# Cross-attention and mixture-of-experts block on one core: the paired value blocks filled by DMA through memory outside the chip

## The chip, the cores and the metric

The kernel runs on one core of a Trainium2 chip. The metric is the device time of one execution in microseconds (us); the median of several runs stands for a kernel. Everything runs in one launch.

## The reference

The inputs are x (4 batches x 1024 tokens x 256), a context of 77 keys per batch, and a mask of the valid keys.

```python
h = layernorm(x)
q, k, v = h @ wq + bq, ctx @ wk + bk, ctx @ wv + bv        # 16 heads of 16
scores = where(mask, -inf, q k^T / 4)                      # per head, 77 keys
x = x + (softmax(scores) v) @ wo + bo
h = layernorm(x)
x = x + shared_ffn(h) + sum over the top 2 of 8 experts of coef_e * expert_e(h)
```

Precision is kept by splitting: float32 operands go through TensorE as a high and a low part, and the values v as three bfloat16 parts.

## The kernel before, in words

Tokens are worked in eight groups (`NG = 8`) of 512, two groups to a batch. A step g of the attention (the inner function `step` of every engine) does for group g ten tiles of scores (n = 0 to 9, `C * NJ`), their exponentials, and then the products with the values; in between it does work for neighbouring groups: the row maxima of group g+1 (12 units, two or so at each n), the output projection of group g-1, normalisation of group g+2. The order on each engine is written out by hand, and semaphores tie the engines together.

**How heads are packed.** The 16 heads form two halves (c = 0, 1) of eight. In each half, tiles j = 0 to 3 hold two heads each: 64 keys of one head in partitions 0 to 63, 64 keys of the next in partitions 64 to 127. Tile j = 4 holds the remaining 13 keys of all eight heads (8 x 13 = 104 partitions). The values must lie in the same packing: for a pair, a block of 128 partitions in which the columns of one head are zero in the other head's partitions. These blocks are `vcur` for batch 0 (and later batch 3) and `vb` (in the trace `spare`) for batches 1 to 3. Per batch and half there are 16 blocks of 51 columns (three parts of 16 dimensions and a denominator column): eight for paired heads, eight for the remaining keys.

**How the blocks are made before.** `v_part` holds the values by key (77 partitions; in the trace it is part of `region`). In sixteen parts (batch x half x k), `values_of` on TensorE multiplies it by a selection matrix `sel_b` into a PSUM bank `ps_q`: for k = 0, the paired tiles, four matmuls of 102 columns; for k = 1, the remaining keys, one of 408 (L1349). `values_of` on VectorE multiplies the bank by the mask `vmask` into the block (L1209). `VALUE_PARTS` sets where: seven parts at n = 3 to 9 of step 0, five at n = 6 to 9 of step 1, four in step 2. Before the first product with the values (`values`, L1433), TensorE waits until the parts of that step are done (`vb_done`).

**SyncE's queue.** SyncE (SPq in the trace) issues nearly all transfers in program order. In step 0 and after, it has for each paired tile the three `qpair` transfers of the next half (L830: they wait for the score of the tile that used the buffer), then at the end of an even step the eight `kmax` transfers for the next batch (`load_kmax`, L814). Row maxima of step 1 (for group 2, `maxima_begin`, `kmax_in`) wait for all eight. `load_kpair` (L823) fetches key pairs for the next batch. Keys already take the way through memory outside the chip: `store` (L807) writes `kscr`, and `load_kpair` and `load_kmax` read it.

**GpSimd** (POOL) clears `v_part` and `kpair` at the start (L885, L889), then works on `norm(0)`, `keep_rest(0)`, `norm(1)` and so on.

```python
                for j in range(j0, j1):                                   # L1346, TensorE, one part
                    last = mm_(ps_q[k][...], sel_b[:, c, j * P:(j + 1) * P], v_part[...], start=True, stop=True)
...
                if g % 2 == 0 and g + 2 < NG:                             # L876, SyncE, end of a step
                    load_kmax(g // 2 + 1)
```

Of the kernel before, what the change touches and what calls it, by code (L numbers as in the profile page):

```python
# [21 lines left out]
P = 128  # L22
C = D // P
# [489 lines left out]
        self.sync, self.gpsimd, self.scalar, self.vector, self.tensor = sync, gpsimd, scalar, vector, tensor  # L513


def build(nc, a, out, kscr, xs, ys):
    ctx = ExitStack()
    with ctx:
        both = Both(nc, ctx)
        routing = Routing(nc, ctx, both)  # L520
        attend = attention(nc, a, kscr, both, routing, xs)
# [40 lines left out]
    sp.dma_start(both.raw[:, s, C, :], down).then_inc(both.w_in[s], 16)  # L562


def attention(nc, a, kscr, both, routing, xs):
# [5 lines left out]
    with ctx:  # L571
# [61 lines left out]
        pf = sb("pf", [P, NPF, GT])  # L633


        sel_b = early([KEYS, C, NJ * P], BF16)
        w_raw = early([P, 4, C, D])
        ctx_t = early([P, C, B * KEYS])
        kt = early([P, C, B, KEYS])
# [36 lines left out]
        kts_stored = sem("kts_stored")  # L676
        kmax_ready = sem("kmax_ready")
        kpair_zeroed = sem("kpair_zeroed")
        vb_mm = sem("vb_mm")
        vb_done = sem("vb_done")  # L680
        vcur_ready = sem("vcur_ready")
# [44 lines left out]

        VALUE_TILES = ((0, NP), (NP, NJ))
        VALUE_PARTS = {(0, j): (j - 3,) for j in range(3, C * NJ)}  # L730
        VALUE_PARTS.update({(1, 6): (7, 8), (1, 7): (9,), (1, 8): (10,), (1, 9): (11,)})
        VALUE_PARTS.update({(2, j): (12 + j - 6,) for j in range(6, C * NJ)})


        CLEAR_AT = {(2 + i // 2, 4 + 5 * (i % 2)): divmod(i, NPIECE) for i in range(2 * NPIECE)}
# [43 lines left out]
        def sync(sp):  # L779
# [24 lines left out]

            def store(part):

                sp.dma_start(kscr[:, part], f32(kts[:, part]).rearrange("p c b k -> p c (b k)")).then_inc(kts_stored, 16)  # L807

            def load_kmax(b):

# [6 lines left out]
            def load_kpair(b, c, r):  # L817

                for e in range(2):
# [2 lines left out]
                    rows = slice(HR * r + HD * e, HR * r + HD * (e + 1))  # L822
                    sp.dma_start(f32(kpair[rows, c, :, FULL * e:FULL * (e + 1)]), src).then_inc(kpair_in, 16)  # L823

            def load_qpair(g, c, j):

                sp.wait_ge(q_hi_ready, C * g + c + 1)
                sp.wait_ge(q_lo_ready, C * g + c + 1)
                for r, q in enumerate((q_hi, q_hi, q_lo)):
                    sp.dma_start(f32(qpair[HR * r:HR * (r + 1), j]), f32(q[HR * j:HR * (j + 1), g % 2, c])  # L830
                                 ).then_inc(qpair_in[j], 16)
# [6 lines left out]

            sp.wait_ge(kts_hi_ready, C)
            store(0)  # L840
            sp.wait_ge(kpair_zeroed, 1)
            sp.wait_ge(kts_stored, 16)
            for c in range(C):
                load_kpair(0, c, 0)
                load_kpair(0, c, 2)
# [1 line left out]
            store(1)  # L847
            for j in range(NP):
                load_qpair(0, 0, j)
            sp.wait_ge(kts_stored, 32)  # L850
            for c in range(C):
                load_kpair(0, c, 1)
            for g in range(2, NG):
# [2 lines left out]
            for g in range(NG):  # L856
                for n in range(C * NJ):
                    c, j = divmod(n, NJ)
                    if j < NP and g + c < NG:
                        sp.wait_ge(sc_filled, C * NJ * g + n + 1)  # L860
                        load_qpair(g + c, 1 - c, j)
                    if j == NP - 1 and g % 2 and g + 1 < NG:
                        for r in range(3):
                            load_kpair(g // 2 + 1, c, r)
                    if (g, n) in CLEAR_AT:
                        if CLEAR_AT[g, n] == (0, 0):
                            sp.wait_ge(both.zero_ready, 1)
# [12 lines left out]

        def gpsimd(pool):
# [7 lines left out]
            g_.memset(f32(kpair[:]), 0.0).then_inc(kpair_zeroed, 1)  # L889

            def norm(g):

# [10 lines left out]

            def keep_last_values():

                pool.wait_ge(vb_done, 4 * B)
# [21 lines left out]
                last.then_inc(v3_ready, 1)  # L928

            norm(0)  # L930
            pool.wait_ge(ksel_in, 16)
            pool.wait_ge(kts_lo_ready, 1)
            keep_rest(0)
# [10 lines left out]
            for step in range(NG):  # L944
                if step + 2 < NG:
                    norm(step + 2)
                exp_low(pool, step, by_pool(step)[0])
                exp_low(pool, step, by_pool(step)[1])
                if step + 2 < NG:
                    pool.wait_ge(mx_used, 3 * TG * (step + 1))  # L950
                    mask_rows(pool, step + 2, row_mask_ready)
                exp_low(pool, step, by_pool(step)[2])
                if step + 2 < NG:
                    biased(step + 2)
                if step == 2:
                    pool.wait_ge(kts_stored, 32)
                    pool.wait_ge(krest_ready, 2 * B)
                    pool.wait_ge(kmax_ready, C)
                    pool.wait_ge(vb_mm, 4 * B)
# [10 lines left out]
        def scalar(act):  # L970
            def copy(dst, src):
                return nc.scalar.activation(dst, src, ACT.Copy)  # L972
# [94 lines left out]
            values_first(0)  # L1067
            rows_high(1)
            values_first(1)
            copy(sel_b[:].rearrange("p c n -> p (c n)"), sel_raw[0:KEYS]).then_inc(consts_ready, 1)  # L1070
# [48 lines left out]
        def vector(dve):  # L1119
# [82 lines left out]

            def values_of(part):

                b, c, k = part // 4, part // 2 % 2, part % 2
                at = slice(k * HC, (k + 1) * HC)
                dve.wait_ge(vb_mm, part + 1)
                dst = vb[:, b - 1, c, at] if b else vcur[:, c, at]
                v_.tensor_tensor(dst.rearrange("p h k v -> p h (k v)"),  # L1209
                                 ps_q[k][:, 0:HC * 3 * VW].rearrange("p (h w) -> p h w", h=HC),  # L1210
                                 vmask[:, at].unsqueeze(2).to_broadcast([P, HC, 3 * VW]), ALU.mult
                                 ).then_inc(vb_done, 1)

# [90 lines left out]
        def tensor(pe):  # L1304
# [33 lines left out]

            def values_of(part):

                b, c, k = part // 4, part // 2 % 2, part % 2
                j0, j1 = VALUE_TILES[k]
                if part >= 2:

                    pe.wait_ge(vb_done, part - 1)
                for j in range(j0, j1):  # L1346
                    h0, nh = TILE_HEADS[j]
                    at, w0 = c * HC + h0, (BLOCK_AT[j] - k * HC) * 3 * VW
                    last = mm_(ps_q[k][:, w0:w0 + nh * 3 * VW], sel_b[:, c, j * P:(j + 1) * P],  # L1349
                               v_part[:, b, at:at + nh].rearrange("p h k v -> p (h k v)"), start=True, stop=True)  # L1350
                last.then_inc(vb_mm, 1)


# [125 lines left out]
            def step(g, u, scores_next=True, rows_next=True, project_next=True):  # L1479
# [762 lines left out]
```

## Time and profile before

| | |
|---|---|
| runs | 510.87, 509.62, 510.78 us; median 510.78 us |
| the profiled execution | 509.39 us, its span 507.6 us |
| mean granted TensorE clock in it | 0.957 of full speed |
| instructions | 11736 |
| attention, step 0 to the last value product | about 35 to 280 us of the span |

The profile is of one execution. Its "chain" view follows the work that ended last back from the end; "timeline" lists instructions by start and duration; "windows" gives busy time and granted TensorE clock in a stretch; an SPq row is the time in which SyncE issues a transfer, which lands later.

### The profile page before, as it was taken

How to read it: one execution, taken by the hardware profiler on the slowest of the kernel's cores; microseconds unless marked ns; L12 is line 12 of the kernel's file. 1: busy time of each engine (PE TensorE's matmuls, PEld its weight loads, DVE VectorE, ACT ScalarE, POOL GpSimd, SP SyncE). 2: the span in 40 equal slices, each digit the busy share in tenths (PEclk: the TensorE clock that was granted, in tenths of full speed). 3: DMA queues.
4: the chain of work that ended last, by engine and by line, in shares of the span. 5: the costliest groups of instructions: out<-in, count | busy, mean ns of one | idle time of the engine just before them, and what ended most of it. 6: DMA issues, size and time to landing. Idle time of an engine off the chain costs nothing.

```text
span 507.6 us, 11736 instructions
## 1 busy us (share of the span) xinstructions
PE 445.2 (88%) x4092; PEld 380.4 (75%) x4092; DVE 374.4 (74%) x943; ACT 275.8 (54%) x571; POOL 227.2 (45%) x267
## 2 busy tenths in 40 slices
PE   4977897989999999999669889689997998999993
PEld 2654875758687787877558778589997998888883
DVE  4779797888887887878675467876653577756887
ACT  4457384562766748474754465446564665554330
POOL 4726333235341422412147747006772377507771
PEclk9988998979999999999987999799998999999999
DMA  8465123153254635554221235227895698855543
GB/s 259 140 227 154 41 70 71 39 176 128 68 179 152 185 125 150 143 151 115 63 63 74 105 106 197 94 65 253 282 285 186 188 287 265 254 189 169 179 150 119
DMA packets 60975, 77.99 MB, mean 154 GB/s; under 512 B 14349, under 2 KB 42998, under 8 KB 60918
## 3 DMA queue, kind: packets, MB, share of 16 engines
q1 hardware_dynamic: 54773, 60.45, 38.9%
q0 software_dynamic: 6144, 16.79, 10.4%
q8 instruction: 35, 0.57, 0.5%
q14 instruction: 23, 0.18, 0.1%
HBM read 30.70 MB, written 33.92 MB: 127 GB/s over the span
## 4 chain that ended last, share of the span: by engine, by line
PE 48%; DVE 17%; ACT 11%; issue 9%; POOL 6%; DMA 5%; SPq 1%; ACTq 0%; DVEq 0%
PE ps_q L1433 11%; POOL rows_by_slot L301 6%; PE ps_q L1318 5%; PE ps_g L2161 5%; DMA region<-rows_by_slot 4%; PE ps_g L2059 3%; DVE p_lo L766 3%; DVE mx L1161 3%; PE ps_u L2059 3%; PE ps_y L2095 3%; ACT pf L1035 3%; PE ps_y L2186 2%; PE ps_r L2144 2%; ACT p_hi L1029 2%; PE ps_sc L1408 1%
## 5 line engine op out<-in xcount | busy, mean ns | idle before, releaser
L766 POOL TENSOR_TENSOR p_lo<-pf,p_hi 128x512 bf16<-128x512 f32 (+1 forms) x24 | 27.9, 1163 | 95.3 <-ACT pf L1035 95.3
L1029 ACT ACTIVATE p_hi<-ps_sc 128x512 f16<-128x512 f32 (+1 forms) x80 | 48.9, 612 | 37.6 <-PE ps_sc L1411 28.7
L2161 PE MATMUL ps_g<-wt,xt_hi 128*128 x312 | 66.2, 295 | 1.8 <-issue 0.9
L1161 DVE TENSOR_REDUCE mx<-ps_mx 128x6 f32<-128x462 f32 (+1 forms) x96 | 53.4, 578 | 10.9 <-PE ps_mx L1380 10.9
L766 DVE TENSOR_TENSOR p_lo<-pf,p_hi 128x512 bf16<-128x512 f32 (+1 forms) x56 | 42.5, 760 | 15.9 <-ACT pf L1035 15.4
L2161 PEld LDWEIGHTS ps_g<-wt,xt_hi 128*128 128x128 f32 x312 | 51.6, 192 | 2.3 <-issue 2.3
L1035 ACT ACTIVATE pf<-ps_sc 128x512 f32<-128x512 f32 (+1 forms) x80 | 49.3, 616 | 0.0
L1380 PE MATMUL ps_mx<-kmax,q_hi 128*128 128x308 f32 (+2 forms) x128 | 49.1, 444 | 0.0
L2161 PE MATMUL ps_g<-wt,xt_lo 128*128 x156 | 44.3, 284 | 0.0
L1961 DVE TENSOR_TENSOR xt_lo<-ps_r,xt_hi 128x512 fp32r<-128x512 f32 (+1 forms) x40 | 27.1, 677 | 22.7 <-ACT xt_hi L1756 22.4
L1745 POOL DMA_INDIRECT raw<-outs_by_slot,region x32 | 30.6, 955 | 28.8 <-DMA outs_by_slot<-yp 16.4
L1375 PE MATMUL ps_mx<-mbias,ident_b 128*128 128x462 bf16 (+1 forms) x96 | 35.4, 369 | 7.8 <-DVE mx L1161 7.7
L1745 POOL DMA_INDIRECT wt<-outs_by_slot,region x32 | 31.5, 984 | 22.5 <-DMA outs_by_slot<-yp 13.1
L1408 PE MATMUL ps_sc<-rhs_mm,sel_r 128*128 128x512 f32 (+1 forms) x80 | 37.6, 471 | 2.2 <-ACT rhs_mm L972 1.2
L301 POOL DMA_INDIRECT rows_by_slot<-region x32 | 32.3, 1009 | 14.4 <-issue 8.9
L2186 PE MATMUL ps_y<-wt,h_hi 128*128 x156 | 38.1, 306 | 0.3 <-DVE h_lo L1980 0.2
L972 ACT ACTIVATE rhs_mm<-ps_t 32x128 fp32r<-32x128 f32 x32 | 8.5, 267 | 50.5 <-PE ps_t L1399 50.2
L1375 PEld LDWEIGHTS ps_mx<-mbias,ident_b 128*128 128x128 bf16 x96 | 9.6, 100 | 34.2 <-DVE mx L1161 19.2
L1833 ACT ACTIVATE sg<-ps_g 128x256 f32<-128x256 f32 (+1 forms) x40 | 15.1, 378 | 33.6 <-PE ps_g L2161 33.5
L2095 PE MATMUL ps_y<-wt,h_hi 128*128 128x256 f32 x128 | 27.4, 296 | 6.8 <-DVE h_lo L1888 6.8
L2144 PE MATMUL ps_r<-ident,region 128*128 128x128 f32 x156 | 25.2, 286 | 6.5 <-DMA region<-rows_by_slot 6.0
L1433 PE MATMUL ps_q<-vcur,p_hi 128*128 128x34 bf16 (+1 forms) x480 | 27.7, 191 | 3.1 <-DVE spare L1209 2.6
(235 smaller groups left out, 1431.2 us busy)
## 6 DMA issues: line engine op xcount, KB each, us to landing
rows_by_slot<-raw SPq DMA_DIRECT2D x8, 1280.0 KB, 5.3
region<-rows_by_slot SPq DMA_DIRECT2D x38, 256.0 KB, 3.4
outs_by_slot<-yp SPq DMA_DIRECT2D x38, 256.0 KB, 3.4
qpair<-q_hi SPq DMA_DIRECT2D x128, 64.0 KB, 2.0
x_res<-x_d SPq DMA_DIRECT2D x8, 512.0 KB, 6.0
qpair<-q_lo SPq DMA_DIRECT2D x64, 64.0 KB, 2.0
out_d<-x_res SPq DMA_DIRECT2D x7, 512.0 KB, 3.5
raw<-eg_d SPq DMA_DIRECT2D x8, 128.0 KB, 2.1
```

The lines of the kernel that those rows point to most:

```text
L301: self.nc.gpsimd.indirect_dma_start(xs[c], bass.IndirectOffsetOnAxis(ap=self.posi[c][:, at, k:k + 1], axis=0), self.norm_row(t), None).the ...
L766: engine.tensor_tensor(p_lo[0:rows, j], pf[0:rows, j % NPF], p_hi[0:rows, j], ALU.subtract).then_inc(done, 1)
L1029: nc.scalar.activation(p_hi[0:rows, j], ps_sc[j % 2][0:rows], ACT.Exp)
L1035: nc.scalar.activation(pf[0:rows, j % NPF], ps_sc[j % 2][0:rows], ACT.Exp).then_inc(pf_ready, 1)
L1161: v_.tensor_reduce(mx[:, i, h0:h1], ps_mx[n % 2][:, 0:(h1 - h0) * KEYS].rearrange("p (h k) -> p h k", k=KEYS), AX.X, ALU.max).then_inc(mx_ ...
L1375: mm_(bank[:, 0:(h1 - h0) * KEYS], ident_b[:], mbias[:, u, i].unsqueeze(1).to_broadcast([P, h1 - h0, KEYS]), start=True, stop=True)
L1380: last = mm_(bank[:, (lo - h0) * KEYS:(hi - h0) * KEYS], q_hi[:, u, c, i * P:(i + 1) * P], kmax[:, c, (lo - c * HC) * KEYS:(hi - c * HC) * ...
L1408: mm_(dst, sel_r[:, c, at], rhs_mm[:, u], start=True, stop=False)
L1433: last = mm_(dst, p[0:rows, n, t * P:(t + 1) * P], held[0:rows, c, BLOCK_AT[j]:BLOCK_AT[j] + nh, part, :], start=(n == 0 and i == 0), stop ...
L1745: nc.gpsimd.indirect_dma_start(dst[:, k], None, ys[c], bass.IndirectOffsetOnAxis(ap=routing.posi[c][:, at, k:k + 1], axis=0)).then_inc(lan ...
L2161: last = mm_(ps_g[b][:, t * 2 * DE:(t + 1) * 2 * DE], x[:, b, t, k], wt[:, bass.ds(e, 1), w + k].rearrange("p o d -> p (o d)"), start=(j = ...
L2186: last = mm_(ps_y[b][:, t], h[:, b, t * P:(t + 1) * P], wt[:, bass.ds(e, 1), w].rearrange("p o d -> p (o d)"), start=(j == 0), stop=(j == 2))
```

## The change

The paired blocks are no longer made by TensorE and VectorE. GpSimd clears the paired half of `vcur` and `vb` after `norm(0)`. At n = 4 of step 0, SyncE writes `v_part` to a new buffer `vscr` outside the chip (77 keys x 4 batches x 16 heads x 51 bfloat16). At n = 6, 7, 8 and 9 it reads back batch 0, 1, 2 and 3: four transfers each (half c x even or odd head e), every one of 64 partitions x 4 heads x 51 bfloat16, which is 256 runs of 102 bytes. The remaining keys stay with TensorE and VectorE: eight parts (batch x half) of one matmul and one multiplication each, two in step 0 (n = 4, 6), two in step 1 (n = 6, 8), four in step 2. The selection matrix `sel_b` keeps the columns of tile 4 alone, and its conversion on ScalarE shrinks from 1280 columns to 256. TensorE waits for `vcur_in` before the value products of step 0 and for `vb_in` before those of step 2.

```diff
-        VALUE_PARTS = {(0, j): (j - 3,) for j in range(3, C * NJ)}
-        VALUE_PARTS.update({(1, 6): (7, 8), (1, 7): (9,), (1, 8): (10,), (1, 9): (11,)})
-        VALUE_PARTS.update({(2, j): (12 + j - 6,) for j in range(6, C * NJ)})
+        VALUE_PARTS = {(0, 4): (0,), (0, 6): (1,), (1, 6): (2,), (1, 8): (3,),
+                       (2, 6): (4,), (2, 7): (5,), (2, 8): (6,), (2, 9): (7,)}
+        PARTS_BY = (2, 4, 8)
...
+            def load_values(b):
+
+                dst = vcur if b == 0 else vb[:, b - 1]
+                for c in range(C):
+                    for e in range(2):
+                        key = REST * (1 - e)
+                        rows = slice(FULL * e, FULL * (e + 1))
+                        sp.dma_start(dst[rows, c, e:HC:2].rearrange("p j k v -> p j (k v)"),
+                                     vscr[key:key + FULL, b, c * HC + e:(c + 1) * HC:2]
+                                     ).then_inc(vb_in if b else vcur_in, 16)
...
+                    if (g, n) == (0, 4):
+                        sp.wait_ge(v3_ready, 2)
+                        sp.dma_start(vscr, v_part[:, :, 0:HEADS].rearrange("p b h k v -> p b h (k v)")).then_inc(kv_stored, 16)
+                    if g == 0 and n >= 6:
+                        sp.wait_ge(kv_stored, 48)
+                        sp.wait_ge(zeroed, 7)
+                        load_values(n - 6)
...
             norm(0)
+            g_.memset(vcur[:, :, 0:HC], 0.0).then_inc(zeroed, 1)
+            g_.memset(vb[:, :, :, 0:HC], 0.0).then_inc(zeroed, 1)
             pool.wait_ge(ksel_in, 16)
...
-                for j in range(j0, j1):
-                    h0, nh = TILE_HEADS[j]
-                    at, w0 = c * HC + h0, (BLOCK_AT[j] - k * HC) * 3 * VW
-                    last = mm_(ps_q[k][:, w0:w0 + nh * 3 * VW], sel_b[:, c, j * P:(j + 1) * P],
-                               v_part[:, b, at:at + nh].rearrange("p h k v -> p (h k v)"), start=True, stop=True)
+                at = c * HC
+                last = mm_(ps_q[c][:, 0:HC * 3 * VW], sel_b[:, c], v_part[:, b, at:at + HC].rearrange("p h k v -> p (h k v)"),
+                           start=True, stop=True)
...
                 if g < 3:
-                    pe.wait_ge(vb_done, VALUE_PARTS[g, C * NJ - 1][-1] + 1)
+                    pe.wait_ge(vb_done, PARTS_BY[g])
+                if g == 0:
+                    pe.wait_ge(vcur_in, 16 * 2 * C)
+                if g == 2:
+                    pe.wait_ge(vb_in, 16 * 2 * C * (B - 1))
```

SyncE in step 0, from the `qpair` transfers of tile n = 3 to the `kmax` transfers. Before:

```order
L830 DMA qpair<-q_hi 32x512 x2
L830 DMA qpair<-q_lo 32x512
L830 DMA qpair<-q_hi 32x512 x2
L830 DMA qpair<-q_lo 32x512
...
L814 DMA kmax<-k_parts 16x2x77 x8
```

With the change, from the write of `vscr` at n = 4 to the same place:

```order
L878 DMA v_parts<-region 308x1x816
...
L841 DMA qpair<-q_hi 32x512 x2
L841 DMA qpair<-q_lo 32x512
L832 DMA vcur<-v_parts 64x4x51 x4
L841 DMA qpair<-q_hi 32x512 x2
L841 DMA qpair<-q_lo 32x512
L832 DMA spare<-v_parts 64x4x51 x4
L841 DMA qpair<-q_hi 32x512 x2
L841 DMA qpair<-q_lo 32x512
L832 DMA spare<-v_parts 64x4x51 x8
L814 DMA kmax<-k_parts 16x2x77 x8
```

Seventeen transfers now stand ahead of `kmax`, and four of them ahead of two `qpair` groups of step 1.

TensorE in step 0 around tile n = 4 (scores into `ps_sc`, maxima into `ps_mx`, value parts into `ps_q`). Before:

```order
L1349 MATMUL ps_q<-region 128x102 x4
L1408 MATMUL ps_sc<-rhs_mm,sel_r 104x512
L1414 MATMUL ps_sc<-q_hi,krest 104x512
L1415 MATMUL ps_sc<-q_hi,krest 104x512
L1416 MATMUL ps_sc<-q_lo,krest 104x512
L1375 MATMUL ps_mx<-mbias,ident_b 128x462
L1380 MATMUL ps_mx<-kmax,q_hi 128x154
L1380 MATMUL ps_mx<-kmax,q_hi 128x308
L1375 MATMUL ps_mx<-mbias,ident_b 128x308
L1380 MATMUL ps_mx<-kmax,q_hi 128x308
L1349 MATMUL ps_q<-region 128x408
```

With the change:

```order
L1426 MATMUL ps_sc<-rhs_mm,sel_r 104x512
L1432 MATMUL ps_sc<-q_hi,krest 104x512
L1433 MATMUL ps_sc<-q_hi,krest 104x512
L1434 MATMUL ps_sc<-q_lo,krest 104x512
L1393 MATMUL ps_mx<-mbias,ident_b 128x462
L1398 MATMUL ps_mx<-kmax,q_hi 128x154
L1398 MATMUL ps_mx<-kmax,q_hi 128x308
L1393 MATMUL ps_mx<-mbias,ident_b 128x308
L1398 MATMUL ps_mx<-kmax,q_hi 128x308
L1367 MATMUL ps_q<-region 128x408
```

The four 102-column matmuls ahead of the scores are gone; the 408-column one stays.

## Rows read from the trace of the kernel before

**Rows 1.** The page: busy time of each engine over the span.
```profile
PE 445.2 (88%) x4092; PEld 380.4 (75%) x4092; DVE 374.4 (74%) x943; ACT 275.8 (54%) x571; POOL 227.2 (45%) x267
```

**Rows 2.** The chain that ended last, 28 to 130 us: start, duration, what.
```profile
47.76 0.49 DVE vcur L1209
...
54.28 0.50 DVE spare L1209
54.83 6.83 PE ps_q L1433 x200
...
80.22 0.36 PE ps_q L1349
...
85.34 0.50 DVE spare L1209
85.89 6.83 PE ps_q L1433 x200
...
109.39 0.52 PE ps_q L1349 x4
...
114.33 0.37 PE ps_q L1349 x4
```

**Rows 3.** Timeline of SyncE's queue, 0 to 80 us: start, duration of the issue.
```profile
4.59 0.43 SPq L795 DMA_DIRECT2D mk_raw<-mask_tok_d  x1
5.07 0.85 SPq L796 DMA_DIRECT2D mt_raw<-mask_key_d  x1
...
16.28 3.62 SPq L823 DMA_DIRECT2D kpair<-k_parts  x8
...
43.65 0.59 SPq L830 DMA_DIRECT2D qpair<-q_lo  x1
45.87 1.14 SPq L830 DMA_DIRECT2D qpair<-q_hi  x2
...
49.25 0.58 SPq L830 DMA_DIRECT2D qpair<-q_lo  x1
...
53.68 4.82 SPq L814 DMA_DIRECT2D kmax<-k_parts  x8
```

**Rows 4.** Timeline of TensorE: end of step 0, then scores and first maxima of step 1.
```profile
52.41 1.05 PE L1311 MATMUL ps_t<-ident,o 128*128 128x128 f32 x8
...
64.36 0.39 PE L1408 MATMUL ps_sc<-rhs_mm,sel_r 128*128 128x512 f32 x1
...
66.17 0.37 PE L1375 MATMUL ps_mx<-mbias,ident_b 128*128 128x462 bf16 x1
```

**Rows 5.** Timelines: last exponential of step 0 (ACT), first maxima read in step 1 (DVE).
```profile
52.60 0.59 ACT L1035 ACTIVATE pf<-ps_sc 104x512 f32<-104x512 f32 x1
...
67.47 1.17 DVE L1161 TENSOR_REDUCE mx<-ps_mx 128x6 f32<-128x462 f32 x2
```

**Rows 6.** View of the tile kpair: from issue to landing, its transfers by DMA (L823).
```profile
DMA to landing us min/median/max: 1.7/1.8/3.1
```

**Rows 7.** View of line L807: from issue to landing, the two stores of the keys.
```profile
DMA to landing us min/median/max: 2.3/3.2/4.2
```

**Rows 8.** DMA queue, 16 to 20 us: packets, MB, share of 16 engines.
```profile
q1 hardware_dynamic: 480, 0.10, 16.0%
```

**Rows 9.** Windows, TensorE: stretch, us, busy (x instructions), granted clock, DMA share, GB/s.
```profile
37.90:40.40 2.50, 0.03 (x1) 1.00 1.07 381
40.65:44.30 3.65, 3.65 (x15) 0.53 0.61 139
...
77.97:82.15 4.18, 4.18 (x20) 0.59 0.44 107
```

**Rows 10.** Timeline of POOL, 0 to 75 us: start, duration.
```profile
0.90 2.98 POOL L885 MEMSET region<- 77x3468 bf16 x1
...
7.59 0.20 POOL L896 TENSOR_TENSOR nmr<-negm,rstd 128x4 f32<-128x4 f32 x1
15.47 1.06 POOL L918 TENSOR_TENSOR krest<-region,ksel 128x208 fp32r<-128x208 f32 x2 [7.68 <-DVE region L1231]
```

More of the change, by code:

```diff
@@ L513, in __init__, with build @@
         self.sync, self.gpsimd, self.scalar, self.vector, self.tensor = sync, gpsimd, scalar, vector, tensor
-def build(nc, a, out, kscr, xs, ys):
+def build(nc, a, out, kscr, vscr, xs, ys):
     ctx = ExitStack()
@@ L520, in build @@
         routing = Routing(nc, ctx, both)
-        attend = attention(nc, a, kscr, both, routing, xs)
+        attend = attention(nc, a, kscr, vscr, both, routing, xs)
         feed = feed_forward(nc, a, out, both, routing, xs, ys)
@@ L562, in load_network, with attention @@
     sp.dma_start(both.raw[:, s, C, :], down).then_inc(both.w_in[s], 16)
-def attention(nc, a, kscr, both, routing, xs):
+def attention(nc, a, kscr, vscr, both, routing, xs):
     x_res, ident, pow_e, hold, xnt_hi, xnt_lo = both.x_res, both.ident, both.pow_e, both.hold, both.xnt_hi, both.xnt_lo
@@ L633, in attention @@
         pf = sb("pf", [P, NPF, GT])
-        sel_b = early([KEYS, C, NJ * P], BF16)
+        sel_b = early([KEYS, C, P], BF16)
         w_raw = early([P, 4, C, D])
@@ L675, in attention @@
         kts_lo_ready = sem("kts_lo_ready")
-        kts_stored = sem("kts_stored")
+        kv_stored = sem("kv_stored")
         kmax_ready = sem("kmax_ready")
-        kpair_zeroed = sem("kpair_zeroed")
+        vcur_in = sem("vcur_in")
+        vb_in = sem("vb_in")
         vb_mm = sem("vb_mm")
@@ L725, in rows_at @@
             return 0 if g == NG else g * TG
-        VALUE_TILES = ((0, NP), (NP, NJ))
-        VALUE_PARTS = {(0, j): (j - 3,) for j in range(3, C * NJ)}
-        VALUE_PARTS.update({(1, 6): (7, 8), (1, 7): (9,), (1, 8): (10,), (1, 9): (11,)})
-        VALUE_PARTS.update({(2, j): (12 + j - 6,) for j in range(6, C * NJ)})
+        VALUE_PARTS = {(0, 4): (0,), (0, 6): (1,), (1, 6): (2,), (1, 8): (3,),
+                       (2, 6): (4,), (2, 7): (5,), (2, 8): (6,), (2, 9): (7,)}
+        PARTS_BY = (2, 4, 8)
         CLEAR_AT = {(2 + i // 2, 4 + 5 * (i % 2)): divmod(i, NPIECE) for i in range(2 * NPIECE)}
@@ L805, in store @@
             def store(part):
-                sp.dma_start(kscr[:, part], f32(kts[:, part]).rearrange("p c b k -> p c (b k)")).then_inc(kts_stored, 16)
+                sp.dma_start(kscr[:, part], f32(kts[:, part]).rearrange("p c b k -> p c (b k)")).then_inc(kv_stored, 16)
             def load_kmax(b):
@@ L840, in sync @@
             store(0)
-            sp.wait_ge(kpair_zeroed, 1)
-            sp.wait_ge(kts_stored, 16)
+            sp.wait_ge(zeroed, 5)
+            sp.wait_ge(kv_stored, 16)
             for c in range(C):
@@ L849, in sync @@
                 load_qpair(0, 0, j)
-            sp.wait_ge(kts_stored, 32)
+            sp.wait_ge(kv_stored, 32)
             for c in range(C):
@@ L888, in gpsimd @@
             g_.memset(v_part[:, :, 0:HEADS, 0, HD:], 1.0).then_inc(zeroed, 1)
-            g_.memset(f32(kpair[:]), 0.0).then_inc(kpair_zeroed, 1)
+            g_.memset(f32(kpair[:]), 0.0).then_inc(zeroed, 1)
             def norm(g):
@@ L904, in keep_last_values @@
             def keep_last_values():
-                pool.wait_ge(vb_done, 4 * B)
+                pool.wait_ge(vb_done, C * B)
+                pool.wait_ge(vb_in, 16 * 2 * C * (B - 1))
                 pool.wait_ge(pv_filled, TG * 2)
@@ L955, in gpsimd @@
                 if step == 2:
-                    pool.wait_ge(kts_stored, 32)
+                    pool.wait_ge(kv_stored, 48)
                     pool.wait_ge(krest_ready, 2 * B)
                     pool.wait_ge(kmax_ready, C)
-                    pool.wait_ge(vb_mm, 4 * B)
+                    pool.wait_ge(vb_mm, C * B)
                     pool.wait_ge(w_lo_ready, 2)
@@ L1069, in scalar @@
             values_first(1)
-            copy(sel_b[:].rearrange("p c n -> p (c n)"), sel_raw[0:KEYS]).then_inc(consts_ready, 1)
+            copy(sel_b[:], sel_raw[0:KEYS].rearrange("p (c n) -> p c n", c=C)[:, :, NP * P:]).then_inc(consts_ready, 1)
             act.wait_ge(project_in, 32)
@@ L1203, in values_of @@
             def values_of(part):
-                b, c, k = part // 4, part // 2 % 2, part % 2
-                at = slice(k * HC, (k + 1) * HC)
+                b, c = divmod(part, C)
+                at = slice(HC, 2 * HC)
                 dve.wait_ge(vb_mm, part + 1)
@@ L1209, in values_of @@
                 v_.tensor_tensor(dst.rearrange("p h k v -> p h (k v)"),
-                                 ps_q[k][:, 0:HC * 3 * VW].rearrange("p (h w) -> p h w", h=HC),
+                                 ps_q[c][:, 0:HC * 3 * VW].rearrange("p (h w) -> p h w", h=HC),
                                  vmask[:, at].unsqueeze(2).to_broadcast([P, HC, 3 * VW]), ALU.mult
@@ L1339, in values_of @@
             def values_of(part):
-                b, c, k = part // 4, part // 2 % 2, part % 2
-                j0, j1 = VALUE_TILES[k]
+                b, c = divmod(part, C)
                 if part >= 2:
                     pe.wait_ge(vb_done, part - 1)
-                for j in range(j0, j1):
-                    h0, nh = TILE_HEADS[j]
-                    at, w0 = c * HC + h0, (BLOCK_AT[j] - k * HC) * 3 * VW
-                    last = mm_(ps_q[k][:, w0:w0 + nh * 3 * VW], sel_b[:, c, j * P:(j + 1) * P],
-                               v_part[:, b, at:at + nh].rearrange("p h k v -> p (h k v)"), start=True, stop=True)
+                at = c * HC
+                last = mm_(ps_q[c][:, 0:HC * 3 * VW], sel_b[:, c], v_part[:, b, at:at + HC].rearrange("p h k v -> p (h k v)"),
+                           start=True, stop=True)
                 last.then_inc(vb_mm, 1)
@@ L2235 @@
     out = nc.dram_tensor("out_d", (B, S, D), F32, kind="ExternalOutput").ap()
+    vscr = nc.dram_tensor("v_parts", (KEYS, B, HEADS, 3 * VW), BF16, kind="Internal").ap()
     kscr = nc.dram_tensor("k_parts", (P, 2, C, B * KEYS), F32, kind="Internal").ap()
@@ L2238 @@
     ys = [nc.dram_tensor(f"outs_by_slot{h}", (n * P, D), F32, kind="Internal").ap() for h, n in enumerate(USED)]
-    build(nc, aps, out, kscr, xs, ys)
+    build(nc, aps, out, kscr, vscr, xs, ys)
     r = _run(nc, [{n + "_d": v for n, v in arrays.items()}], core_ids=[0])
```

## The prediction

> **What bounds the kernel now.** I read the page first. TensorE is busy 88% of the span and VectorE 74% [rows 1]: neither is free in the attention, but the shares say nothing of the first three steps, which are all the change touches. So I read the chain through them. In steps 0 and 1 the blocks' multiplications on VectorE (0.49 us each) stand in the chain in front of the value products: five of them in step 0, the first at 47.76, the last ending at 54.78, whereupon the 200 value matmuls start at 54.83 [rows 2]. In step 1 it is a TensorE part (0.36) and a last multiplication (0.50) before the products at 85.89; in step 2 two groups of four narrow matmuls (0.52, 0.37) [rows 2]. That is what the change can take away. Then I read SyncE's queue, where it adds. From 43.65 to 58.5 that queue issues nearly without a pause: two `qpair` groups between 45.87 and 49.83, two more, and eight `kmax` transfers from 53.68, in 4.82 us [rows 3]. The first maxima of step 1, which need all eight, start at 66.17 [rows 4]. A last transfer issued at about 58 and taking 1.8 us to land [rows 6] is there at about 60: some 6 us of slack. Whether the change fits into these 6 us is the question.
>
> **Step 0, what goes.** Seven parts on VectorE become two, and four narrow matmuls of each k = 0 part go. Of the five multiplications in the chain one stays (n = 6) and a matmul group ahead of it goes, so I take off 5 x 0.49 = 2.45 less what little the remaining part costs, and put TensorE's readiness for the value products at 54.83 - 2.4 = 52.4. Can another engine stop it there? ScalarE's last exponential ends at 53.19 [rows 5], but it waits for scores that come earlier too; the transposes that now end at 53.46 [rows 4] move with them. So 52.4 unless the new wait is later.
>
> **Step 0, what comes.** TensorE now waits for `vcur`. SyncE has a gap between 44.24 and 45.87 [rows 3], which takes the write of `vscr`. The two stores of the keys, 308 KB each, took 2.3 and 4.2 us to land [rows 7]; the write of the values is 1.6 times as large, so 3 to 5 us, landed between 47.5 and 49.5. Batch 0 is read after the `qpair` group of n = 6, which now ends at 49.83 [rows 3] and, with scores half a microsecond earlier, at about 49.2: the write is hidden behind that group. For the issue of one read the nearest row is `kpair`, also from memory outside the chip into strips: eight in 3.62 us, 0.45 each [rows 3]. Four take 49.2 to 51.0, the last issued at 50.55 and landed 1.8 us later [rows 6], at 52.4, or 52.8 with some delay between them. So the value products start at 52.8, 2.0 earlier, and step 1's scores at 64.36 [rows 4] - 2.0 = 62.4.
>
> **Do small runs cost more on the engines?** 480 packets of up to 256 bytes took 16% of 16 engines for 4 us [rows 8]: 0.16 x 16 x 4 / 480 = 21 ns each. A read has 256 runs plus some 32 completions, 18 per engine, so 0.4 us: just under the 0.45 of its issue. The queue of SyncE is the bound, not the engines.
>
> **Step 1, what comes.** In order, each `qpair` group costing 1.14 + 0.04 + 0.59 and a gap, 1.87 [rows 3]: group n = 7 to 52.9, four reads to 54.7, group n = 8 to 56.6, eight reads to 60.2, `kmax` in 4.82 to 65.0 [rows 3]. That 4.82 is not 8 x 0.45 = 3.6: one of the eight took a microsecond longer. For the seventeen extra transfers I add 0.6 for such a long issue. The last `kmax` is issued at 65.2 and lands at 67.0. The maxima of step 1 would want it at 66.17 - 2.0 = 64.2. **So TensorE stands still for 2.8 us, and the maxima start 0.8 later than before**; all that step 0 gained is gone. Queued behind that wait on TensorE are the scores from n = 2 on, the output projection, and with them ScalarE and VectorE; VectorE used to take the first maxima at 67.47 [rows 5], 0.7 after they were there, so it feels less than TensorE.
>
> Standing still has a second price. After 2.5 us without work (37.9 to 40.4) the granted clock was 0.53 for 3.65 us, after the idle before 77.6 it was 0.59 for 4.18 us [rows 9]. At full clock the first stretch would have taken 3.65 x 0.53 = 1.9, so 1.7 us is lost on TensorE. The 0.7 of VectorE and its own work cover part; I charge 0.7, between nothing and 1.7, nearer to neither.
>
> The delayed `qpair` groups of step 1 do no harm: those of n = 7 and 8 are issued by 56.6 for scores after 62.4; those of the second half are issued from 65.2 on, some 7 us before their scores. `kpair` for the next batch comes a step ahead of its use.
>
> **Steps 1 and 2, what goes.** Three of five parts in step 1: 0.36 + 0.50 from the chain [rows 2] and about 0.1 for a group of four matmuls merged, 1.0. In step 2 the count on VectorE stays four; four matmuls become one twice, 0.2 of 0.52 + 0.37 [rows 2].
>
> **Edits costing nothing.** The two clears on POOL: 816 and 2448 bfloat16 columns at 2.98 us per 3468 [rows 10] are 0.7 and 2.1 us, after a row that ends at 7.79, with the next one at 15.47 [rows 10] waiting for VectorE. If that cover were gone they would delay `keep_rest`, at most 2.8. The smaller `sel_b` copy is off the chain; the wait for `vb` comes 30 us after its reads.
>
> **Sum.** Maxima of step 1 later +0.8, clock +0.7, parts of step 1 -1.0, step 2 -0.2: +0.3. Step 0's 2.0 is not in it because the `kmax` wait sets the time anew. Against the profiled execution, 509.39, that is 509.7. The median of the runs is 510.78, 1.4 above it; on that scale I forecast **511.1**.
>
> **Rival A, the queue holds (faster).** `kmax` is issued in time: the reads take less than 0.45 and no long issue falls among them, so that it lands by about 64.5 and TensorE hardly waits. Then -2.0 - 1.0 - 0.2 = -3.2: 507.6. For it: without any long issue (0.6 of mine and 1.2 in the 4.82) the last `kmax` lands 1.8 earlier, at 65.2, a wait of one microsecond. Against it: that long issue is in the row of `kmax` itself [rows 3]. SyncE spends 0.45 on an issue whose packets take the engines 0.4 [rows 3, 8]. Here the Trainium skill speaks otherwise: DMA: Bandwidth & Descriptors, section Issuing engines are not separate DMA queues, calls the time to issue usually small relative to the transfer itself. By that rule the sixteen reads would hardly lengthen the queue, and the sum would be this rival's; the trace does not agree, with issue as long as the engines' work. Chance 0.2.
>
> **Rival B, the reads are dearer to issue (slower).** A read has 256 runs, `kpair` 64. The mask transfer of 616 runs took 0.85 to issue, though the one before it, of 1024 runs, took 0.43 [rows 3]. These are the ends. If a read takes 0.65, the sixteen add 3.2 us: `vcur` lands 0.8 later and `kmax` at 70.2, another 3.2 on the maxima: 514.3. It decides from about 0.55 per read, where the loss exceeds 1.5. For it: the 0.85 and `qpair`'s own 0.59. Against it: `kpair` comes from the same kind of memory. Chance 0.25.
>
> **Rival C, little changes place.** If the `vscr` write lands late (4.2 x 1.6 = 6.7, at 51.0), `vcur` comes near 54.6 and step 0 gains nothing, while the wait for `kmax`, then issued 1.8 later, keeps its length: 511.1 + 1.8 = 512.9. Chance 0.1, half of it counted as no change and half as slower.
>
> **How the numbers follow.** 0.3% is 1.5 us, about what a measurement of this kernel tells from no change: faster is below 509.3, slower above 512.3. The forecast has 0.45, A 0.2, B 0.25, C 0.1. No change is 0.45 + 0.05, slower 0.25 + 0.05. So faster 0.2, same 0.5, slower 0.3. The forecast's own range, with the clock free or at its full 1.7 and the long issue there or not, is 509.5 to 512.8; to hold 8 in 10 it reaches to A and B: 507.8 to 514.4.
>
> **What would show it.** Right: no multiplication of a paired block in steps 0 to 2; value products of step 0 near 52.8, released by a DMA; `kmax` issued to about 65.6; TensorE idle just before the first maxima of step 1, released by the DMA of `kmax`; a granted clock near 0.5 after that. Wrong: reads issued in clearly more or less than 0.45; no idle before those maxima (A); value products after 54 (C); or a difference that first appears after step 2, where nothing of mine acts.

## The result, and the profile after

The changed kernel takes 515.0 us (median of 17 runs, 510.35 to 526.12), the kernel before, run beside it, 510.07 us (17 runs, 507.38 to 514.29). The ratio is 1.0067, with a 95% interval of 1.0036 to 1.0098: **slower by 0.67%**, some 3.4 us. (The ratio leaves out the five executions of the changed kernel that took over 1.5% longer than its fastest; the medians hold them all.) The profiled execution took 512.81 us, its span 510.9 us, at a mean granted clock of 0.946.

The page's busy times answer to [rows 1]: TensorE and VectorE did what the change says, 32 matmuls and eight multiplications fewer, and that tells nothing of the time.

```profile
PE 446.1 (87%) x4060; PEld 382.2 (75%) x4060; DVE 370.7 (73%) x935; ACT 274.8 (54%) x571; POOL 230.0 (45%) x269
```

SyncE's queue after (start, duration of the issue; compare [rows 3]):

```profile
46.04 0.98 SPq L878 DMA_DIRECT2D v_parts<-region  x1
...
50.30 1.14 SPq L841 DMA_DIRECT2D qpair<-q_hi  x2
51.49 0.58 SPq L841 DMA_DIRECT2D qpair<-q_lo  x1
52.18 2.66 SPq L832 DMA_DIRECT2D vcur<-v_parts  x4
54.95 1.20 SPq L841 DMA_DIRECT2D qpair<-q_hi  x2
...
56.88 3.06 SPq L832 DMA_DIRECT2D spare<-v_parts  x4
60.04 1.20 SPq L841 DMA_DIRECT2D qpair<-q_hi  x2
...
61.97 5.48 SPq L832 DMA_DIRECT2D spare<-v_parts  x8
67.49 3.87 SPq L814 DMA_DIRECT2D kmax<-k_parts  x8
```

The sixteen reads hold the queue for 2.66 + 3.06 + 5.48 = 11.20 us, and `kmax`, issued from 53.68 on before, is issued from 67.49 on. The line's own view (shortest/median/longest issue in ns; then the landing):

```profile
L832 SPq DMA_DIRECT2D spare<-v_parts x12: 573/622/1059, 56.9 to 66.8; - x12
L832 SPq DMA_DIRECT2D vcur<-v_parts x4: 616/617/682, 52.2 to 54.2; - x4
...
DMA to landing us min/median/max: 2.2/2.4/2.8
```

TensorE's waits in 35 to 64 us (line, releaser: us in total, times, longest); the second is the wait for `vcur`, for which the view knows no releaser:

```profile
PE ps_mx L1393 <- DVE mx L1182: 3.4, 3, 2.5
PE ps_q L1451 <- issue: 1.9, 1, 1.9
```

and in 60 to 95 us:

```profile
PE ps_mx L1393 <- DMA kmax<-k_parts: 5.0, 1, 5.0
PE ps_q L1367 <- DVE x_res L1210: 1.8, 1, 1.8
```

TensorE's timeline (compare [rows 4]): transposes at the end of step 0, first scores and first maxima of step 1.

```profile
53.72 1.03 PE L1332 MATMUL ps_t<-ident,o 128*128 128x128 f32 x8
...
66.14 0.39 PE L1426 MATMUL ps_sc<-rhs_mm,sel_r 128*128 128x512 f32 x1
...
73.05 0.55 PE L1393 MATMUL ps_mx<-mbias,ident_b 128*128 128x462 bf16 x1 [4.95 <-DMA kmax<-k_parts]
```

The transposes are through at 54.75, yet the value products start at 56.61. Maxima that followed the scores by 1.81 us follow them now by 6.91. Around that idle time the windows (TensorE busy, granted clock, DMA share, GB/s) show a low clock, as after the idle stretches of [rows 9]: 0.51 from 70.00 to 73.05, while TensorE still stood, and 0.50, the lower of its two levels (1.2 and 2.4 GHz), up to 76.20. From 76.40 to 86.80 it is 0.98, and then low a second time, just ahead of the value products:

```profile
73.05:76.20 3.15, 3.15 (x10) 0.50 0.42 104
...
87.00:90.60 3.60, 3.60 (x11) 0.53 0.40 95
...
73.05:85.60 12.55, 10.80 (x55) 0.85 0.34 81
85.60:91.78 6.18, 6.16 (x27) 0.72 0.36 88
```

Measured from the first scores of one step to those of the next (rows `ps_sc<-rhs_mm,sel_r` of TensorE's timeline, in us), in profiled executions:

| | step 0 | step 1 | step 2 | sum | rest of the span after it |
|---|---|---|---|---|---|
| before | 29.13 | 31.30 | 32.57 | 93.00 | 379.4 |
| before, a second profile | 29.06 | 31.12 | 31.36 | 91.54 | 383.6 |
| changed | 28.78 | 35.17 | 29.95 | 93.90 | 379.6 |
| rest of the reads behind `kmax` | 29.58 | 30.44 | 31.16 | 91.18 | 379.0 |
| rest of the reads after step 1 | 29.95 | 27.82 | 32.19 | 89.96 | 379.6 |
| ... and write and first reads early | 26.86 | 28.13 | 29.97 | 84.96 | 380.5 |
| the same, a second profile | 26.84 | 27.84 | 29.95 | 84.63 | 387.4 |
| ... and `kmax` before n = 8 | 26.84 | 27.84 | 30.89 | 85.57 | 378.9 |

Against the two profiles of before, step 1 lost 3.9 to 4.1 us, step 2 won 1.4 to 2.6, step 0 won next to nothing. The start of step 0 (37.36 against 35.23) differs between executions by itself, as the experiments show, and so does the rest of the span.

### The profile page after: what moved, and what is told of

Same layout as the page of the kernel before. It is cut to its first block and busy times, and to the rows that moved or that the text cites. A ratio compares the mean times of both kernels' runs of the same rounds, so it can differ in the third digit from the quotient of the medians.

```text
span 510.9 us, 11688 instructions
## 1 busy us (share of the span) xinstructions
PE 446.1 (87%) x4060; PEld 382.2 (75%) x4060; DVE 370.7 (73%) x935; ACT 274.8 (54%) x571; POOL 230.0 (45%) x269
## 3 DMA queue, kind: packets, MB, share of 16 engines
HBM read 31.12 MB, written 34.43 MB: 128 GB/s over the span
## 5 line engine op out<-in xcount | busy, mean ns | idle before, releaser
L1993 DVE TENSOR_TENSOR hid<-sg,ps_g 128x256 f32<-128x256 f32 (+1 forms) x40 | 16.5, 413 | 19.3 <-ACT sg L1855 19.3
L2183 PEld LDWEIGHTS ps_g<-wt,xt_lo 128*128 128x128 f32 x156 | 30.1, 193 | 0.0
```

The source lines that it names most:

```text
L2183: last = mm_(ps_g[b][:, t * 2 * DE:(t + 1) * 2 * DE], x[:, b, t, k], wt[:, bass.ds(e, 1), w + k].rearrange("p o d -> p (o d)"), start=(j = ...
```

## The experiments

The expectations call the runs e1 to e10, and the headings give these names. My theory after this result: the issue of the reads on SyncE's queue is the whole loss, by way of `vcur` in step 0 and `kmax` in step 1. Rivals: the clears on GpSimd delay the start, small runs load the DMA engines, or the blocks' transfers lose more than the parts ever cost.

**1 (e1). `kmax` first.** The reads of batches 1 to 3 are issued behind `kmax`.

```diff
-                    if g == 0 and n >= 6:
+                    if (g, n) == (0, 6):
...
-                        load_values(n - 6)
+                        load_values(0)
...
                     load_kmax(g // 2 + 1)
+                if g == 0:
+                    for b in range(1, B):
+                        load_values(b)
```

> The changed kernel with the twelve reads for batches 1 to 3 moved behind the eight kmax transfers; only the four reads for batch 0 stay ahead of them. Queue theory (the loss is kmax issued late): kmax goes out from about 57 us instead of 67.5, lands by about 63, the 5.0 us of idle before the first maxima of step 1 is gone or under 1 us, and the time falls 4 to 6 us below the changed kernel, to 1 to 3 us below the kernel before. Rival, the clears on POOL delay everything before step 0 by 2 us: the time falls by 3 us at most and stays at or above the kernel before. Rival, the loss is the wait for vcur in step 0 (1.9 us): no change against the changed kernel beyond 1 us.

511.23 us against 511.61; ratio 0.9997 (0.9964 to 1.003). The timeline of SyncE and TensorE's waits of this run, 38 to 100 us:

```profile
54.55 2.67 SPq L832 DMA_DIRECT2D vcur<-v_parts  x4
...
61.11 5.57 SPq L814 DMA_DIRECT2D kmax<-k_parts  x8
66.72 7.90 SPq L832 DMA_DIRECT2D spare<-v_parts  x12
```

```profile
PE ps_q L1454 <- issue: 2.7, 1, 2.7
PE ps_q L1370 <- DVE x_res L1213: 1.8, 1, 1.8
PE ps_sc L1429 <- DMA kpair<-k_parts: 1.6, 1, 1.6
PE ps_sc L1432 <- DMA qpair<-q_lo: 0.3, 1, 0.3
```

The `kmax` wait is gone and the loss with it. The 1 to 3 us below the kernel before that I had expected did not come: 7.9 us of issues do not vanish by standing later, now `kpair` is late by 1.6 and `qpair` by 0.3, and the wait for `vcur` stays.

**2 (e2). No transfers at all.** Neither write nor reads; GpSimd fills the blocks with 1 instead of 0.

```diff
-                        sp.dma_start(vscr, ...).then_inc(kv_stored, 16)
...
-                        load_values(n - 6)
...
-                    pe.wait_ge(vcur_in, 16 * 2 * C)
...
-                    pe.wait_ge(vb_in, 16 * 2 * C * (B - 1))
+                    pe.wait_ge(zeroed, 7)
```

> The changed kernel without the write of the values and without the sixteen reads: the paired blocks stay filled with the constant 1, so the attention's values are wrong and the routing with them. It shows what is gained by taking the paired parts off TensorE and VectorE when nothing is added to the queue. Queue theory: no wait for vcur, kmax at about 60 us, 3 us faster than the kernel before (about 507). If the removed parts were worth little (ScalarE sets step 0), it is within 1 us of the kernel before. If the clears on POOL cost 2 us before step 0, it gains 1 us at most.

504.25 us; ratio 0.983 (0.9773 to 0.9888). That is 8.7 us, more than twice the 3.2 that I had worked out for the parts. Its steps 0 to 2 take 86.14 us, 5.4 and 6.9 less than the two profiles of before. What lies behind them is not comparable, since other values go into the routing; but the gain of the removed parts, taken alone, was clearly undersized. `kmax` is issued 19.0 us after step 0's first scores here (53.00 - 33.97), in the kernel before 18.5, in the changed one 30.1. The clears on GpSimd stayed in, so they are not what costs the time.

**3, 4, 5 (e3, e4, e7). The price of an issue, by itself.** To the kernel before, at the same four places, sixteen reads are added that nobody uses. They differ in shape: 64 partitions x 4 runs of 100 bytes; 64 partitions x one run of 400 bytes; 16 partitions x 16 runs of 100 bytes. (GpSimd waits in step 2 until they have landed.)

```diff
+                    if g == 0 and n >= 6:
+                        load_dummy(n - 6)
```

> The kernel before, its computation unchanged, with sixteen reads nobody uses at the places where the change has its own (64 partitions x 4 runs of 100 bytes, from memory outside the chip into a free strip of region). It has the queue's cost without any of the gain. Queue theory: 0.66 us per read, kmax issued 10 us later and landed near 72, 5 us of idle before the first maxima of step 1, 4 to 6 us slower than the kernel before. The rivals (clears, wait for vcur) say no slower than 0.5 us.

> The same as e3, but each read is one run of 400 bytes per partition: the same bytes and partitions, 64 runs instead of 256. If the price of an issue goes with the number of runs, a read costs 0.45 us like kpair, kmax is 3.4 us earlier than in e3 and the loss is 2 to 3 us less. If it goes with partitions or bytes, the read costs 0.66 us and the time is that of e3.

> The kernel before with sixteen unused reads as in e3, each of 256 runs of 100 bytes, but 16 partitions x 16 runs, the partitions of kpair, in place of 64 x 4. e3 and e4 showed 0.66 and 0.63 us per read with 256 and 64 runs on 64 partitions. If the price of an issue goes with partitions, it is 0.45 here as in kpair and kmax, kmax goes out 3 us earlier than in e3, and the loss is about half. If neither partitions nor runs set it, it is 0.66 and the time that of e3.

Measured: 517.73 us, ratio 1.0122 (1.0071 to 1.0173); 518.37, ratio 1.0141 (1.0089 to 1.0193); 513.55, ratio 1.0024 (0.9985 to 1.0063). The view of the line that issues them, of the three runs in this order (shortest/median/longest in ns), each with `kmax` behind them in SyncE's timeline:

```profile
L833 SPq DMA_DIRECT2D region<-c_sel_d x16: 616/617/1228, 50.1 to 64.9; - x16
...
65.61 3.86 SPq L816 DMA_DIRECT2D kmax<-k_parts  x8
```

```profile
L833 SPq DMA_DIRECT2D region<-c_sel_d x16: 587/597/1358, 51.8 to 66.6; - x16
...
67.20 3.85 SPq L816 DMA_DIRECT2D kmax<-k_parts  x8
```

```profile
L834 SPq DMA_DIRECT2D region<-c_sel_d x16: 447/468/1577, 51.0 to 64.1; - x16
...
64.61 3.71 SPq L816 DMA_DIRECT2D kmax<-k_parts  x8
```

Sixteen unused reads over 64 partitions, with all else of the kernel before in place, cost 1.2 to 1.4%. One run per partition instead of four changes the issue from 617 to 597 ns and leaves the cost within the noise, so small runs as such are out as the cause. 16 partitions instead of 64, with as many runs, bring the issue down to 468 ns. Among these three shapes the price goes with the partitions and hardly with the runs, which is why `kpair`, 16 partitions, was the wrong row to take it from. It is no rule for every shape: the mask transfer `mk_raw` of [rows 3] covers 128 partitions and took 0.43 us to issue.

TensorE waited 4.4, 2.4 and 2.7 us for `kmax`. What the lower price is worth in the total stays open. In e7 `kmax` goes out 28.4 us after step 0's first scores, against 30.2 in e3 and 28.8 in e4; I had expected 3 us less than in e3, but one issue took 1.58. The profile of e7, of the slowest of its ten executions (515.70 us), has nearly the same steps 0 to 2 as that of e4 (95.24 and 95.40 us), though by the ratios e7 is 1.2% the faster.

These kernels have no clears on GpSimd, and their step 0 starts at 35.44, 38.42 and 36.21; the second of the experiments, with the clears, starts it at 33.97. So the later start in the changed kernel's profile is not the clears' doing.

**6 (e5). The remaining reads after step 1.** As in the first experiment, but at the end of step 1.

```diff
-                if g == 0:
+                if g == 1:
                     for b in range(1, B):
                         load_values(b)
```

> The changed kernel with the twelve reads for batches 1 to 3 at the end of step 1, after the last kpair transfers, where the queue has nothing to issue for some 9 us; batch 0 stays at n = 6 of step 0. In e1 these reads stood between kmax and step 1's qpair groups and TensorE waited 1.6 us for kpair and 0.3 for qpair. Queue theory: kmax issued from about 24 us after the start of step 0, no wait for kmax, kpair or qpair; the wait for vcur in step 0 (1.9 to 2.7 us) stays. From the first scores of step 0 to those of step 3 about 90 us (before 93.0, changed 93.9), 1.5 to 3 us faster than the kernel before. If the queue's place does not matter beyond kmax, it is e1's time, no different from before.

509.09 us against 511.99; ratio 0.9946 (0.991 to 0.9983): faster than the kernel before. Step 1 is down to 27.82 us, 3.3 to 3.5 less than before, with no wait for `kmax`, `kpair` or `qpair`. What is left is the wait for `vcur`, in 35 to 64 us:

```profile
PE ps_q L1454 <- issue: 3.3, 1, 3.3
```

**7 (e6). Write and first reads early.** In addition to the sixth, the write is issued at n = 3, ahead of that tile's `qpair` group, and batch 0 is read at n = 4, where the queue has a gap.

```diff
+                    if (g, n) == (0, 3):
+                        sp.wait_ge(v3_ready, 2)
+                        sp.dma_start(vscr, ...).then_inc(kv_stored, 16)
                     c, j = divmod(n, NJ)
...
-                    if (g, n) == (0, 4):
-                        sp.wait_ge(v3_ready, 2)
-                        sp.dma_start(vscr, ...).then_inc(kv_stored, 16)
-                    if (g, n) == (0, 6):
+                    if (g, n) == (0, 4):
                         sp.wait_ge(kv_stored, 48)
```

> e5 with the write of the values at n = 3 ahead of that tile's qpair group, and the four reads of batch 0 at n = 4, ahead of the qpair groups of the next step. Queue theory: vcur has landed before TensorE is ready for the value products, the wait for it (1.9 to 2.7 us in the changed kernel and e1) is gone, and the time falls another 1 to 2 us, 3 to 5 us below the kernel before; kmax is as late as in e5. If the write takes longer to land than the 4 us allowed, the queue stands still at n = 4 and the wait stays. If step 0 is held by ScalarE or VectorE as before, the gain over e5 is under 0.5 us.

505.19 us against 511.99; ratio 0.9863 (0.9815 to 0.9911). **This beats both kernels.** SyncE's timeline, and what is left of waits for transfers in 62 to 121 us:

```profile
42.63 0.99 SPq L871 DMA_DIRECT2D v_parts<-region  x1
...
47.49 2.66 SPq L832 DMA_DIRECT2D vcur<-v_parts  x4
...
59.31 4.39 SPq L814 DMA_DIRECT2D kmax<-k_parts  x8
...
85.74 8.29 SPq L832 DMA_DIRECT2D spare<-v_parts  x12
```

```profile
PE ps_mx L1396 <- DMA kmax<-k_parts: 0.8, 1, 0.8
```

The first read follows the write's issue after 4.9 us, 1.1 us after the transfer ahead of it in the queue; it waits there for the write alone, the clears being long done, so that is the write's whole way (4.7 us in the second profile). Step 0 is 2.3 us shorter than before. The total is 7.0 us below the kernel before by the ratio, more than the 3 to 5 that I had expected; part of it is step 2, 2.2 us shorter than in the sixth although nothing was moved there (see below).

**8 (e8). `kmax` before the last `qpair` group.** On top of the seventh.

```diff
+                    if (g, n) == (0, 8):
+                        load_kmax(1)
...
-                if g % 2 == 0 and g + 2 < NG:
+                if g % 2 == 0 and g + 2 < NG and g > 0:
```

> As the version with the early write, but the eight kmax transfers of step 0 stand ahead of the last qpair group (n = 8), one group of 1.87 us earlier. Queue theory: the remaining kmax wait of 0.8 us goes (maxima of step 1 follow its scores by 1.8 us, as in the kernel before), step 1 starts and ends about 0.8 us earlier, the total is 0.5 to 1 us below the early-write version's 505.2, and no wait for qpair comes in step 1. Rival (the start of step 1 has spare time on VectorE): no change, within 0.5 us.

506.91 us against 511.4; ratio 0.9877 (0.9823 to 0.9931). The wait is gone, step 1 is 0.3 us shorter than in the profile with the wait, but the total cannot be told from the seventh's. The second profile of the seventh kernel, further down, lists no such wait either: its `kmax` is issued 22.6 us after step 0's first scores instead of 23.6, without the long issue (2.14 us for two `qpair` transfers, elsewhere some 1.16) that the first profile has ahead of it. The gain that I had expected did not show; in this profile step 2 took 0.9 us longer than in the seventh's.

**9, 10 (e9, e10). The seventh kernel and the kernel before, each once more, for a second profile.**

> The early-write version once more, unchanged, for a second profile. If the granted clock of 1.00 through steps 1 and 2 belongs to its order of work, the profile shows it again, and step 3's scores come about 85 us after step 0's; if it was chance, stretches near 0.6 to 0.8 come back in step 1's end or step 2's end, and step 3 comes 88 to 92 us after step 0.

> The kernel before once more, unchanged, for a second profile. If its low-clock stretches (0.79 ahead of step 1's value products, 0.65 ahead of step 2's) belong to its order of work, they are there again and step 3's scores come about 93 us after step 0's; if they were chance, they lie elsewhere and step 3 comes several us earlier or later.

These ask whether the large gain of steps 1 and 2 is luck of the clock. Windows of TensorE at the end of step 1 up to its value products, in the second profile of before:

```profile
77.50:85.60 8.10, 7.06 (x36) 0.79 0.40 98
...
78.10:82.30 4.20, 4.20 (x17) 0.60 0.43 106
```

and in the second profile of the seventh kernel:

```profile
76.00:81.66 5.66, 4.78 (x28) 1.00 0.37 91
```

The kernel before has its low clock at the same place again (0.60, and 0.59 in [rows 9]), the seventh again has 1.00. Steps 0 to 2 take 84.63 us against 84.96, and in before 91.54 against 93.00. All six profiles without the paired parts and without a long wait for `kmax` (e1, e2, e5, e6, e8, e9) have 1.00 throughout step 1, so in step 1 the difference belongs to the kernels.

In step 2 it does so only in part. Here is the whole step in the second profile of before, in the second of the seventh kernel and in that of the eighth, which does the same work in it as the seventh:

```profile
95.37:126.73 31.36, 27.42 (x317) 0.95 0.45 137
```

```profile
91.26:121.21 29.95, 25.66 (x310) 1.00 0.52 150
```

```profile
94.29:125.18 30.89, 26.68 (x310) 0.94 0.52 146
```

The low stretch of before lies at the same place in both profiles, but lasts 6.6 us in the first (109.00 to 115.60, 0.51) and 3.2 in the second (109.80 to 113.00, 0.50). At a clock of 0.94 to 0.95 step 2 takes 31.13 to 31.36 us with the paired parts (e10, e3, e4, e7) and 30.87 to 31.16 without them (e1, e2, e8): some 0.3 us. At 1.00 it takes 29.95 to 29.97 (changed, e6, e9). So about 1 us of step 2's gain is clock, which e1, e2 and e8, with the same work in step 2, did not have in their profiles. (The 32.19 of e5, at 0.95, hold an idle time of 1.05 us amid the value products, for which the profile shows no releaser.)

The one time of the seventh's second profile, 510.46, is long behind these steps: its span after them is 387.4 us, where the other profiles in the table have 378.9 to 383.6. Why is not shown.

## Why the prediction was right or wrong, point by point

On the scale of 510.78 the time is 514.2, just within the range (the plain median, 515.0, lies above it). But "no change" was given the largest chance, and it was Rival B that came: reads dearer to issue, 514.3 predicted, 514.2 by the measured ratio. That the two agree to 0.1 us is in part luck: the profiles show a larger loss and a larger gain than that rival has, as worked out below.

**The step that failed: 0.45 us for the issue of one read**, taken from `kpair`. It measured 0.62, with the longest 1.06: sixteen took 11.20 us instead of 7.2 plus 0.6. They landed 2.4 us after it, not 1.8, which adds to the wait for `vcur`. The rival had its place and its price (0.65) right, but no rule behind it: of the two mask transfers that it named, the one over 77 partitions took 0.85 to issue and the one over 128 took 0.43. It got 0.25 because I weighed by the kind of memory and by runs, and runs hardly count in e3 and e4. Rival A leaned on the Trainium skill, DMA: Bandwidth & Descriptors, section Issuing engines are not separate DMA queues, by which the time to issue is usually small beside the transfer. The traces here disagree: an issue took 0.62 us, a quarter of the 2.4 us in which the transfer landed, and sixteen unused ones cost 1.2%.

**Step 0: readiness right, `vcur` late.** I put TensorE's readiness at 52.4. With the early reads the value products start 17.20 us after step 0's first scores, which is 35.23 + 17.20 = 52.4 on the scale of before. In the changed kernel they start 19.25 after them, 0.35 less than before instead of 2.0, after a wait of 1.9. Three things hold `vcur`. The reads begin at 52.18, 14.8 us after the step's start where I had foreseen 14.0: the `qpair` group of n = 5 went out only 0.2 us earlier within the step than before, and that of n = 6 went out 0.5 us after the queue was free (50.30), though its scores had ended at 48.63; the profile does not show for what. Four reads take 2.66 us instead of 1.8. And the last lands 2.4 us after its issue instead of 1.8. That the write hides behind that group was right: it took 4.9 us in the seventh kernel (predicted 3 to 5), so Rival C did not come.

**Step 1: the right mechanism, mis-sized.** The wait for `kmax`, predicted at 2.8, was 5.0, chiefly by the same error of the issue price. The maxima then came 5.1 later relative to the scores. The low clock behind it came as described, 0.50 from 73.05 to 76.20, and the second one, from 87.00 to 90.60, follows the wait for `x_res`, as in the kernel before. From first maxima to step 2's scores the changed kernel took 101.31 - 73.05 = 28.26 us, the seventh kernel's second profile, with 1.00 throughout, 91.26 - 65.24 = 26.02: 2.2 us, which I put down to both stretches of low clock together (over step 1 TensorE is busy for 28.45 us in the one and 25.39 in the other, with 309 and 308 instructions). Against the kernel before, which has the second stretch too, that part of step 1 is 1.1 to 1.2 us shorter (29.49 and 29.32). My sum had 0.3 for it, 1.0 of parts less 0.7 of clock.

**Steps 1 and 2: the removed parts were worth more than 1.2.** From first maxima to value products before took 19.55 (second profile), the seventh kernel 81.66 - 65.24 = 16.42: 3.1 us where I had 1.0. The low stretch of 4.20 us at 0.60 would be 2.5 at full clock, so 1.7 of the 3.1 is clock. I had that stretch among my rows [rows 9] and read it only as the price of standing still; I did not ask whether it would go if the parts went. The other 1.4 is work. Here I had misread the chain: in step 1 it has one more multiplication, which I left out. With it my 1.0 would have been 1.5, which fits, though no run took that multiplication out by itself.

```profile
83.86 0.49 DVE spare L1209
```

In step 2 the gain was 1.4 to 2.6 where I had 0.2. For the work 0.2 was about right (some 0.3 at the like clock); the rest is clock.

So the changed kernel is the sum of a gain and a loss, both larger than I thought. In the terms of my sum, against the two profiles of before: the maxima of step 1 come 4.8 us later, where I had 0.8 and Rival B 4.0; from there to step 2's scores it is 1.1 to 1.2 shorter, where both have 0.3; step 2 is 1.4 to 2.6 shorter, where both have 0.2. That is 0.9 to 2.4 us slower, against some 3.4 in the runs (1.8 to 5.0 by the interval).

Seen from the seventh kernel, the gain in steps 0 to 2, by the second profiles, is 91.54 - 84.63 = 6.9 us. Against it step 0 loses 1.9 to the wait for `vcur` (28.78 against 26.84) and step 1 loses 7.3 (35.17 against 27.84), 5.1 of wait and 2.2 of low clock. Moving the same transfers, with no other edit, turns +0.67% into -1.4%.

**Two smaller sums.** A read makes 272 packets (256 runs and 16 more), not 288: sixteen unused ones raise the profile page's count from 60975 in before to 65327 in e3. At 21 ns a packet that is 0.36 us on the engines instead of 0.4. And by the terms that it names, the forecast's own range begins at 509.8 (511.1 - 0.7 - 0.6), not 509.5. Nothing hangs on either.

**The edits costing nothing.** The clears do lie under POOL's idle time, as foreseen [rows 10]; TensorE's waits list none for `vb` in step 2. POOL's timeline after:

```profile
8.68 0.78 POOL L950 MEMSET vcur<- 128x816 bf16 x1
9.40 2.14 POOL L951 MEMSET spare<- 128x2448 bf16 x1
```

`keep_rest` follows at 16.43, released by VectorE and not by them.

## What to carry to other kernels

A queue that issues transfers in program order is an engine with its own busy time: add up its issues by rows of the same shape, and see what stands behind them, before calling a transfer hidden. Transfers needed late belong behind those needed soon, and not just behind: the `kmax`-first version traded a wait of 5.0 us for one of 1.9, now for `kpair` and `qpair`. Where a low clock stands next to work that a change removes, price the change both with the low clock and without it.

## What the runs showed of the hardware that was not expected

- On SyncE's queue the issue of a read from memory outside the chip took 0.43 to 0.47 us with 16 partitions (medians of `kpair` and e7) and 0.60 to 0.62 with 64, whether with 64 or 256 runs; yet the mask transfer over 128 partitions took 0.43 [rows 3]. What sets the price is not settled. In each set of sixteen, some issue took 0.4 to 1.1 us longer than the median (longest 1.06 to 1.58).
- An idle time of the same 1.77 us, TensorE waiting for `x_res`, stands ahead of the low clock in the kernel before and ahead of full clock in the seventh. Timelines of the second profiles, before first:

```profile
77.50 0.53 PE L1349 MATMUL ps_q<-region 77*128 77x408 bf16 x5 [1.77 <-DVE x_res L1189]
```

```profile
76.67 0.35 PE L1370 MATMUL ps_q<-region 77*128 77x408 bf16 x1 [1.77 <-DVE x_res L1213]
```

  In the stretch ahead of these rows TensorE was busy 9.21 of 11.45 us before and 9.19 of 10.76 in the seventh. What in this decides the clock stays open; no run varied it alone.
- The first scores of step 0 came between 33.97 and 40.40 us in these profiles, without a visible relation to the edits. I did not look into the cause.
